# A graph network with routed experts on one core: the routed product turned by VectorE in blocks, the output copied inside the routed stage, and the first norm made by ScalarE and GpSimd between copies of turned tiles

### What does this kernel compute?

```python
def _layernorm(x, axis=-1, eps=1e-05):
    m = jnp.mean(x, axis=axis, keepdims=True)
    v = jnp.var(x, axis=axis, keepdims=True)
    return (x - m) / jnp.sqrt(v + eps)
...
        h = x
        for l in range(L):
            h_new = gatv2_layer(h, Wsrc[l], bsrc[l], Wdst[l], bdst[l], attn[l], src, dst)
            h = layer_norm(h_new + h, ln_w[l], ln_b[l])
        return layer_norm(h, on_w, on_b)
...
        up = jax.nn.silu(jnp.einsum('td,edh->teh', xt, Wu) + bu)
        gt = jnp.einsum('td,edh->teh', xt, Wg) + bg
        act = up * gt * w_full[:, :, None]
        y = jnp.einsum('teh,ehd->td', act, Wd) + w_full @ bd
        sh = jax.nn.silu(xt @ sWu + sbu) * (xt @ sWg + sbg)
        y = y + sh @ sWd + sbd
...
    x = x + _L0_gnn_ref(_layernorm(x, axis=-1), ...)
    x = x + _L0_ffn_ref(_layernorm(x, axis=-1)[None], ...)[0]
    return x
```

### What was edited?

It has three parts. The hidden values of the routed experts are turned by VectorE, in 16 block transposes for each tile, and TensorE's four transposes, the PSUM tile between and VectorE's copy are gone. The output is copied at the end of the routed stage by two DMAs, one on SyncE's queue and one on ScalarE's, of rows of 1,500 elements in place of 3,000. The first norm has no stage of its own any more: the nodes come in in four pieces, behind the tails, and the node weights right behind them; ScalarE makes sums and squares, GpSimd the roots; tile 0 is normed while the edges are looked at, and the others inside `project`, between ScalarE's copies of turned tiles. `root` is the function that the later norms use already, with 10 small operations one after the other. The body of `norm_block` that is left out is removed.

```diff
-def norm_block(nc, K, name, src, dst, weight=None, bias=None, also=None, load=None, load_to=None, ahead=None,
-               rows_from=None, arrived=None):
...
+class InputNorm:
+    def __init__(self, nc, K, x, ctx):
         def sem(n):
...
+            return ctx.enter_context(stage_semaphore(nc, f"ln_in_{n}"))
+        self.K, self.x = K, x
+        self.arrived = [sem(f"arrived{i}") for i in range(len(IN_PIECES))]
+        self.summed, self.mean_made, self.squares_made, self.roots_made, self.normalised, self.polished = (
+            sem(n) for n in ("summed", "mean_made", "squares_made", "roots_made", "normalised", "polished"))
+        self.total, self.less, self.ssq, self.r, self.t, self.shift = (
+            ctx.enter_context(nc.sbuf_tensor(f"ln_in_{n}", [P, NT], F32))
+            for n in ("total", "less", "ssq", "r", "t", "shift"))
+    def load(self, sp, x, padded):
+        for i, (a, z) in enumerate(IN_PIECES):
+            if z < NT:
+                sp.dma_start(self.x[:, a:z, :], x[a * P:z * P, :].rearrange("(t p) d -> p t d", p=P))\
+                  .then_inc(self.arrived[i], 16)
+                continue
+            sp.dma_start(self.x[:, a:NT - 1, :], x[a * P:(NT - 1) * P, :].rearrange("(t p) d -> p t d", p=P))\
+              .then_inc(self.arrived[i], 16)
+            sp.wait_ge(padded, 1)
+            sp.dma_start(self.x[0:NLAST, NT - 1, :], x[(NT - 1) * P:N, :]).then_inc(self.arrived[i], 16)
+    def mean(self, act, t):
+        for i, (a, z) in enumerate(IN_PIECES):
+            if t == a:
+                act.wait_ge(self.arrived[i], 32 if z == NT else 16)
+        act.activation(self.K.h[:, t, :], self.x[:, t, :], ACT.Copy, accum_out=self.total[:, t:t + 1])\
+           .then_inc(self.summed, 1)
+    def square(self, act, t):
+        act.wait_ge(self.mean_made, t + 1)
+        act.activation(self.K.h[:, t, :], self.x[:, t, :], ACT.Square, bias=self.less[:, t:t + 1],
+                       accum_out=self.ssq[:, t:t + 1]).then_inc(self.squares_made, 1)
+    def normalise(self, act, t):
+        act.wait_ge(self.roots_made, t + 1)
+        act.activation(self.K.h[:, t, :], self.x[:, t, :], ACT.Identity, bias=self.shift[:, t:t + 1],
+                       scale=self.r[:, t:t + 1]).then_inc(self.normalised, 1)
+    def act(self, act, first, last):
+        for t in range(first, last + 2):
+            if t < last:
+                self.mean(act, t)
+            if first < t <= last:
+                self.square(act, t - 1)
+            if t - 2 >= first:
+                self.normalise(act, t - 2)
+            yield
+    def pool(self, pool, first, last):
+        step = Chain(pool, self.polished)
+        step.n = 11 * first
+        for t in range(first, last + 1):
+            if t < last:
+                pool.wait_ge(self.summed, t + 1)
+                pool.tensor_scalar(self.less[:, t:t + 1], self.total[:, t:t + 1], -1.0 / DM, None, ALU.mult)\
+                    .then_inc(self.mean_made, 1)
+            if t > first:
+                o = slice(t - 1, t)
+                pool.wait_ge(self.squares_made, t)
+                root(pool, step, self.ssq[:, o], self.r[:, o], self.t[:, o])
+                step(pool.tensor_tensor(self.shift[:, o], self.less[:, o], self.r[:, o], ALU.mult))
+                pool.sem_inc(self.roots_made, 1)
+IN_PIECES = ((0, 1), (1, 3), (3, 6), (6, NT))
+IN_FIRST = 1
+IN_BESIDE = (0, 4, 3, NT)
+def order_edges(nc, K, A, norm, weights):
...
                   .then_inc(edges_in, 16)
-                half = NT // 2
-                sp.dma_start(x_in[:, 0:half, :], x[0:half * P, :].rearrange("(t p) d -> p t d", p=P))\
-                  .then_inc(arrived[0], 16)
-                sp.wait_ge(x_padded, 1)
-                sp.dma_start(x_in[:, half:NT - 1, :], x[half * P:(NT - 1) * P, :].rearrange("(t p) d -> p t d", p=P))\
-                  .then_inc(arrived[1], 16)
-                sp.dma_start(x_in[0:NLAST, NT - 1, :], x[(NT - 1) * P:N, :]).then_inc(arrived[1], 16)
                 sp.wait_ge(tails_set, 2)
                 sp.dma_start(K.srt_src[0:1, E:ES], tails[:, 0, :]).then_inc(tails_out, 16)
                 sp.dma_start(K.srt_dst[0:1, E:ES], tails[:, 1, :]).then_inc(tails_out, 16)
+                norm.load(sp, x, x_padded)
+                weights(sp)
                 sp.wait_ge(tails_out, 32)
 
             @block.gpsimd
@@ -349,11 +270,17 @@
                 pool.memset(nxt[:, EC - 1:EC], SENTINEL).then_inc(last_set, 1)
                 pool.memset(tails[:, 0, :], 0).then_inc(tails_set, 1)
                 pool.memset(tails[:, 1, :], SENTINEL).then_inc(tails_set, 1)
+                norm.pool(pool, 0, IN_FIRST)
+            @block.scalar
+            def _(act):
+                for _ in norm.act(act, 0, IN_FIRST):
+                    pass
 
             @block.vector
             def _(dve):
                 step = Chain(dve, stepped)
-                dve.memset(x_in[:, NT - 1, :], 0.0).then_inc(x_padded, 1)
+                dve.memset(norm.x[:, NT - 1, :], 0.0).then_inc(x_padded, 1)
...
-    def pool(self, pool):
+    def count(self, pool):
         pool.iota(self.ig[:, :], [[1, NG]], base=0, channel_multiplier=0,
                   allow_small_or_imprecise_dtypes=True).then_inc(self.iota_made, 1)
 
+    def pool(self, pool):
         for c in range(UNITS):
             pool.wait_ge(self.units_made, c + 1)
             for i, arr in enumerate((self.K.srt_src, self.K.srt_dst)):
...
+        @block.gpsimd
+        def _(pool):
+            tables.count(pool)
+            norm.pool(pool, IN_FIRST, NT)
+            tables.pool(pool)
...
             def turn(t):
+                pe.wait_ge(norm.normalised, t + 1)
...
         def _(act):
+            tiles = norm.act(act, IN_FIRST, NT)
             for t in range(NT):
+                if t < len(IN_BESIDE):
+                    for _ in range(IN_BESIDE[t]):
+                        next(tiles, None)
...
                 x_in = K.hdp[:, :, 0:2, :].rearrange("p t a n -> p t (a n)").bitcast(F32)[:, :, 0:DM]
-                arrived = [c2.enter_context(stage_semaphore(nc, f"nodes_arrived{i}")) for i in range(2)]
-                order_edges(nc, K, A, x_in, arrived)
-                def weights_after_nodes(sp):
-                    sp.wait_ge(arrived[0], 16)
-                    sp.wait_ge(arrived[1], 32)
-                    start(sp)
-                norm_block(nc, K, "ln_in", x_in, K.h, arrived=arrived, ahead=weights_after_nodes)
-                project(nc, K, 0, A, Tables)
+                norm = InputNorm(nc, K, x_in, c2)
+                order_edges(nc, K, A, norm, start)
+                project(nc, K, 0, A, Tables, norm)
         edge_logits(nc, K, 0, A)
...
+SQUARE = 32
...
+        def hand_out(eng, i):
+            rows = (slice(0, N // 2), slice(N // 2, N))[i]
+            eng.wait_ge(all_added, 1)
+            eng.dma_start(out[rows, :].rearrange("n d -> (n d)").rearrange("(a b) -> a b", b=1500),
+                          K.acc_tab[rows, :].rearrange("n d -> (n d)").rearrange("(a b) -> a b", b=1500))\
+               .then_inc(out_written[i], 16)
+            eng.wait_ge(out_written[i], 16)
...
+            hand_out(sp, 0)
...
                 pool.wait_ge(y_out[k], 16 * turn + 16)
                 pool.nop(nofuse=True)
+            pool.sem_inc(all_added, 1)
...
-            def turn_act(n, k):
-                pe.wait_ge(act_made, n + 1 + C)
-                pe.nop(nofuse=True)
-                for c in range(KH):
-                    last = pe.transpose(psX[:, 0, c * P:(c + 1) * P], aa[:, k, c * P:(c + 1) * P], K.ident[:, :])
-                last.then_inc(act_turned, 1)
             def down(n, k):
                 s = slot_of(n)
 
@@ -2622,17 +2558,14 @@
 
             def step(n, k, it):
                 s = gate(n, k, it)
-                turn_act(n - 1, 1 - k)
                 up(n, k, s)
                 down(n - 1, 1 - k)
 
             def last(turn):
                 n = 2 * turn + 1
                 s = gate(n, 1, turn)
-                turn_act(n - 1, 0)
                 up(n, 1, s)
                 down(n - 1, 0)
-                turn_act(n, 1)
                 down(n, 1)
             in_pairs(pe, first, step, last)
...
             in_pairs(act, first, step, last)
+            hand_out(act, 1)
...
             def take_act(n, k):
-                dve.wait_ge(act_turned, n + 1)
+                dve.wait_ge(act_made, n + 1 + C)
                 dve.nop(nofuse=True)
-                dve.tensor_copy(aT[:, k, :, :].rearrange("p c n -> p (c n)"), psX[:, 0, :]).then_inc(actT_made, 1)
+                for q in range(P // SQUARE):
+                    tokens = slice(q * SQUARE, (q + 1) * SQUARE)
+                    for r in range(P // SQUARE):
+                        units = slice(r * SQUARE, (r + 1) * SQUARE)
+                        last = dve.transpose(aT[units, k, :, tokens],
+                                             aa[tokens, k, :].rearrange("p (c u) -> p c u", c=KH)[:, :, units])
```

(57 more changed lines are left out.)

### Where does the old version spend its time?

How to read it: one execution, slowest core, us unless ns; L and a number is a source line. 1 busy time by engine, 2 the same in 40 slices (tenths; PEclk the granted TensorE clock), 3 DMA queues, 4 the chain that set the end, 5 groups by cost and what they waited for, 6 DMA issues and landing times. The chain is left out here.

```text
span 2725.2 us, 50550 instructions
## 1 busy us (share of the span) xinstructions
PE 2400.5 (88%) x8992; PEld 1378.8 (51%) x8993; DVE 1839.9 (68%) x7143; ACT 1221.4 (45%) x4147; POOL 1131.8 (42%) x1505
## 2 busy tenths in 40 slices
PE   4997999929997997999929995998599999999995
PEld 2554555515554664555515553887245455554542
DVE  4886999968997976999968997758232232223221
ACT  1005999928885215999928886630000000000000
POOL 0104666627774104666627774210233333333330
PEclk9998999969998998999969998898799999999997
DMA  4005888818896005888838985212672565255223
GB/s 156 22 24 192 267 263 266 261 54 308 305 304 221 24 24 193 266 264 264 265 126 305 306 302 174 65 63 59 183 187 48 129 143 126 46 130 138 48 46 80
DMA packets 143642, 452.86 MB, mean 166 GB/s; under 512 B 23921, under 2 KB 50834, under 8 KB 143486
## 3 DMA queue, kind: packets, MB, share of 16 engines
q0 software_dynamic: 74816, 328.91, 38.7%
q1 hardware_dynamic: 68754, 123.14, 16.0%
HBM read 417.66 MB, written 38.30 MB: 167 GB/s over the span
## 5 line engine op out<-in xcount | busy, mean ns | idle before, releaser
L949 POOL DMA_INDIRECT lg_hse<-hs_table,src_columns x368 | 353.7, 961 | 327.3 <-POOLq L806 123.3
L1047 PE MATMUL lg_ps<-hd_parts,lg_ohT 128*128 x2208 | 439.5, 329 | 49.5 <-ACT lg_ohT L1095 27.0
L1147 DVE CUSTOM_DVE_ANT_0 lg_tt<-lg_tt,lg_arow 128x96 f32<-128x96 f32 x2208 | 408.9, 247 | 0.0
L2647 ACT ACTIVATE h<-h 128x512 f32<-128x512 f32 x46 | 28.9, 629 | 754.0 <-DVE h L2685 754.0
L1047 PEld LDWEIGHTS lg_ps<-hd_parts,lg_ohT 128*128 128x128 bf16 x2208 | 208.5, 97 | 308.6 <-issue 189.9
L1051 PE MATMUL lg_ps<-lg_hse,ident 128*128 128x388 f32 x736 | 300.5, 490 | 0.0
L2580 PE MATMUL routed_psG<-expert_weights,h 128*128 x552 | 251.2, 605 | 33.6 <-issue 17.3
L1312 PE MATMUL ag_ps<-expert_weights 128*128 128x388 f32 x736 | 243.0, 494 | 12.0 <-ACT expert_weights L1327 12.0
L1312 PE MATMUL ag_ps<-ag_msg,ag_oh 128*128 128x388 f32 x736 | 242.4, 493 | 11.8 <-ACT ag_msg L1327 11.8
L2616 PE MATMUL routed_psY<-expert_weights,h 128*128 x736 | 246.4, 488 | 2.5 <-DVE h L2699 2.5
L2580 PE MATMUL routed_psU<-expert_weights,h 128*128 x552 | 244.5, 592 | 0.0
(11 more groups left out here) (420 smaller groups left out, 3850.9 us busy)
## 6 DMA issues: line engine op xcount, KB each, us to landing
lg_dstrow<-sorted_dst SPq DMA_DIRECT2D x184, 128.0 KB, 4.9
expert_weights<-in_L_ffn_Wu_dram SPq DMA_DIRECT2D x36, 384.0 KB, 7.4
expert_weights<-in_L_ffn_Wg_dram SPq DMA_DIRECT2D x36, 384.0 KB, 13.7
expert_weights<-in_L_ffn_Wd_dram SPq DMA_DIRECT2D x9, 1536.0 KB, 22.4
lg_hse<-hs_table,src_columns POOLq DMA_INDIRECT x368, 5.2
xn_table<-expert_weights SPq DMA_DIRECT2D x11, 384.0 KB, 4.0
hs_table<-proj_row SPq DMA_DIRECT2D x10, 388.0 KB, 2.3
hs_table<-mid_row SPq DMA_DIRECT2D x10, 388.0 KB, 2.4
```

Of the source, the lines that this page charges most:

```text
L949: self.pool.indirect_dma_start(self.hse[:, k, j, :], None, self.K.hs_tab, bass.IndirectOffsetOnAxis(ap=self.K.srccol[:, 2 * n + j:2 * n + ...
L1047: last = pe.matmul(ps[q][j][:, a, 0:HW], ohT[:, k % ONEHOT_SLOTS, j * P:(j + 1) * P], K.hdp[:, bass.ds(b, 1), part_, a * HW:(a + 1) * HW], ...
L1147: last = dve.tensor_tensor_reduce(out=t4[:, x // HH, cols], in0=t4[:, x // HH, cols], in1=arow[:, x // HH % 2, cols], scale=1.0, scalar=0. ...
L2647: act.activation(su[:, k, :], su[:, k, :], ACT.Silu).then_inc(silu_made, 1)
```

### What were the times without the change?

| | before |
|---|---|
| median of 3 runs | 2728.53 us (2725.99 to 2729.68) |
| the profiled execution, its time and its span | 2726.92 us, span 2725.2 us |
| PE busy | 2400.5 us (88%) |
| DVE busy | 1839.9 us (68%) |
| ACT busy | 1221.4 us (45%) |
| POOL busy | 1131.8 us (42%) |
| from 2060 to 2670 us: PE, DVE, ACT busy | 609.35, 180.21, 24.54 us of 610 |
| from 2060 to 2670 us: granted clock of PE | 1.00 |
| DMA while the nodes, and then the weights, come in | 400 to 410 GB/s in most slices |
| nodes, node weights | 3,750 KB, 4,608 KB |

### What did the forecast say?

The prediction took TensorE as the limit of the routed stage, busy for 609 of 610 us. It summed 2728.5 - 22 (transposes) - 8 (start) + 2 (last tile and output copy) = 2700 us, range 2692 to 2708.

### What happened to the run time?

Run time went down by 0.8%.

The changed kernel takes 2706.32 us (2705.33 to 2706.41, four runs) against 2727.8 us; the ratio is 0.992 with a 95% interval of 0.9907 to 0.9932, so 21.5 us faster. The prediction was 2700 us within 2692 to 2708.

What follows compares the result with a forecast made beforehand.

Steps and rivals of the forecast that it cites:

- TensorE's time for four transposes: Routed stage: leaving out four transposes saves TensorE 0.43 to 0.60 us for each of 46 tiles, taken as 22 us.
- VectorE would pay out of slack: Routed stage: block transposes cost VectorE 3.2 to 4.9 us a tile, while it is busy for 180 of 610 us.
- The last tile: End of the routed stage: 16 blocks replace 0.60 us of transposes and a copy, 2.5 to 4 us more.
- The start: Sort stage and projection: the projection starts near 31 us instead of 39.6, 8 us won.
- The output copy: End of the kernel: the stage saved before the output copy gives back about 1 us.

### Why was the prediction right, and which terms were mis-sized?

**The main cause of the 21.5 us is TensorE's time for four transposes in a stage in which TensorE never rests.** The forecast took 0.43 to 0.60 us for each of 46 tiles, 22 us together. The period of a tile fell from 15.90 to 15.46 us, 0.44 (the forecast read 15.85 between two rows of VectorE; TensorE's own rows give 15.90). That is 19.4 us in the 44 periods between the up products of the second and the last routed tile. The change gained 20.9 us there. The other 1.5 us, which the forecast did not contain, are the gate product of the last tile: it took 5.41 us at a mean granted clock of 1.00, where it had taken 6.95 at 0.77, after a wait of 2.5 to 2.6 us both times. It took 6.95 and 7.07 us in the two kernels in which VectorE copies the turned tiles out of PSUM, and 5.41 in the five with VectorE's blocks, also in the one that kept TensorE's transposes; why is open. So part of the way to 22 us is luck. With the turning alone changed, the kernel took 2712.6 us against 2727.7. With the four transposes left on TensorE for nothing, beside VectorE's blocks, the period was 15.90 us again and the kernel took 2723.6. The busy time of 0.60 us of a pipelined group overlaps with what follows; the distance from its start to the next start, 0.43, was the price.

**That VectorE would pay out of slack was right.** The forecast estimated 3.2 to 4.9 us for 16 blocks; they took 5.04 (302 ns each, 0.315 from start to start), just past the upper end. VectorE's busy time in 540 us rose from 160 to 307 us and TensorE stayed busy for all 540.

**The last tile was the first mis-sized term.** The forecast gave it 2.5 to 4 us. From the last up product to the last addition of y it lost 6.0 us (24.67 gained ahead, 18.68 behind). The last two down products had been 2.99 us apart, and now TensorE waits 7.34 us between them: 4.35 more. That is 5.04 us of blocks less VectorE's copy of 0.69: before, TensorE's transposes were done while VectorE had yet to add y, so that only the copy stood on the path. This alone is just past the upper end; the forecast left out the clock and the tile before. The last down product took 7.96 us instead of 6.86, with a mean granted clock of 0.68 in place of 0.79, between the levels of 1.2 and 2.4 GHz: 1.1 more. The last but one down product lost the other 0.5. With the last tile alone turned on TensorE the stretch from the end of the last but one down product to the last addition was 10.8 us, as before the change, against 16.2, and the kernel took 2698.7 us.

**The start was the second, and its timing was right.** The forecast let the two small copies of the sorted lists queue behind nodes and weights and the projection start near 31 us; it started at 31.06, and at 31.1 to 32.4 in the five kernels with this start. What failed is the step from "the projection starts 8 us earlier" to "8 us won". At the up product of the second routed tile 3.8 us were left, and with the norm alone changed the kernel took 2723.0 us, 4.7 less than before. The largest piece, 2.5 us, went at the fifth tile. There VectorE waits for gathers of the edge tables that GpSimd issues. GpSimd now makes the roots of the norm ahead of them, and its first gather came 2.63 us after the start of VectorE's index row, where it had been 0.35 (85.01 and 85.36 us before the change). TensorE then waited 8.07 us for VectorE instead of 5.59, and its next product took 10.40 us instead of 9.67, 0.7 more. With two more steps of the norm ahead, the gather came after 0.56 us and TensorE waited 5.21. Another 0.6 us went in the first product, 10.93 us against 10.33. From the sixth tile of the projection (4.65 us left) to the gate product of the second routed tile (2.79 left) another 1.9 us went, which is not explained; it is within the scatter, since four kernels with the same first part began that gate product at 1961.89 to 1964.41 us, against 1967.20 before. The 3.8 us at the up product behind it hold 0.44 of the first transposes left out and 0.55 of that gate product, 7.18 us in place of 7.73 at a granted clock of 0.74 in place of 0.69.

**The output copy gave about twice its term.** The forecast gave 1 us for the stage that is gone. From the last addition to the issue of the copy 10.85 us became 8.01, and from issue to end 13.98 became 14.9: 1.9 us in sum. This part was not run alone, but from the last addition to the end the three kernels with the old copy took 24.8 to 25.4 us and the four with the new one 22.6 to 22.9. Whether the second queue or the shorter rows cost the 0.9 us was not tried.

Sum of the profiled executions: -3.8 at the start, -20.9 in the tiles, +6.0 in the last tile, -1.9 at the output make -20.6 us, against the forecast of -8, -22 and +2 (the last tile and the output copy together). The measured 2706.3 us lies 1.7 us inside the range: the largest term held, and the start and the last tile were too hopeful by 4.2 and 2.0 to 3.5 us.

### What carries over to other kernels?

Work that leaves a saturated engine is worth the distance between starts in the steady state, and what the other engine needs for it stands on the path in full where the pipeline drains: look at the last tile by itself, and let it go the other way if that is shorter. An earlier start of a stage is only won if the waits inside it move as well; follow the next wait that another engine ends, and ask what the change puts in front of that engine's work. An engine that is idle on the page can still be late, if the new work stands in its queue ahead of the one instruction that others wait for.

### What did the runs show of the hardware?

GpSimd's small steps of the roots take 0.19 us, but some took 0.5 to 1.2 us, and these end when an instruction of VectorE ends. From the timelines after, GpSimd first, then VectorE:

```profile
48.45 0.92 POOL L1528 TENSOR_SCALAR ln_in_r<-ln_in_ssq 128x1 int32<-128x1 int32 x1
...
55.71 0.19 POOL L1533 TENSOR_TENSOR ln_in_r<-ln_in_r,ln_in_t 128x1 f32<-128x1 f32 x1
```

```profile
48.36 0.97 DVE L851 TENSOR_TENSOR proj_rest<-proj_row,hd_parts 128x776 f32<-128x776 f32 x1
...
55.33 0.95 DVE L841 TENSOR_REDUCE proj_rest<-proj_prod 128x8 f32<-128x768 f32 x1
```

The step at 48.45 lasts to 49.37, and VectorE's addition of two operands in SBUF to 49.33; the step at 55.71, under a reduction with one operand, takes 0.19. The steps of 0.5 us end with a cast of VectorE, which has one operand. Both stretched the roots that the gathers stood behind: those of one tile took 7.2 us (64.21 to 71.38) beside such instructions, and 2.9 us (58.46 to 61.38) without. The Trainium skill, page "SBUF — State Buffer", section "Who interferes with whom", says that a VectorE instruction with two SBUF inputs contends with a GpSimd instruction that reads SBUF, and that on trn2 a reduction never does; by that rule, the trace agrees for the addition and the reduction shown.

The Trainium skill, page "VectorE: DVE Perf Modes", section "The three transpose paths", gives 311 ns for a 128x128 bf16 transpose on VectorE, in 32x32 blocks only. Here a full turn of 128x128 f32 took a quarter of 16 instructions, 5.04 / 4 = 1.26 us, against 0.43 / 4 = 0.11 us of TensorE's stream; no run here has a bf16 transpose.

The same wait of 7.34 us was followed by a last down product of 6.92 us (mean granted clock 0.78), 7.96 (0.68), 8.22 (0.65) and 8.34 (0.65) in four kernels, so the length of the wait alone doesn't fix what the clock costs.

Leaving its loop before the last tile, VectorE stood 6.15 us without work ("issue"). Before, VectorE waited 8.03 us at this place for TensorE's transposes, which is longer; now the blocks start late, and the last but one down product waits 0.27 us for them.
